# Rows of shifts in 3 transfers instead of 16, waves eight half units ahead instead of six, and the stacking of a group in five pieces

### What does this kernel compute?

```python
def _L1_attn_ref(x, Wq, Wk, Wv, Wo, bo):        # x: (8, 1024, 384), layer-normed
    H, HD, SCALE = 12, 32, 32 ** -0.5
    q = (x @ Wq.T).reshape(b, n, H, HD).transpose(0, 2, 1, 3)
    ...                                          # k and v alike
    scores = jnp.einsum('bhqd,bhkd->bhqk', q, k) * SCALE
    probs = jax.nn.softmax(scores, axis=-1)
    out = jnp.einsum('bhqk,bhkd->bhqd', probs, v)
    out = out.transpose(0, 2, 1, 3).reshape(b, n, c)
    return out @ Wo.T + bo
```

### What does the change do?

- `load_rows` issues 3 transfers for a block instead of 16. For this `shift` becomes a tile of 8 partitions (one for each half of the queries and head) by 128 queries, which VectorE writes with 4 small operations of 8 x 32 instead of one of 128 x 32.
- `AHEAD` goes from 6 to 8. The row loads of a block are now issued in even units, one unit earlier in the program than before.
- `stack` is cut into five pieces, one in each of five successive units: two of six transfers for the queries, two of six for the keys, one for the values. Each piece waits only for what it copies, and the first for the last reading of the scores (`exp_ready`) in place of the last weighing (`pv_ready`). The pieces come ahead of the row load of the same unit; those of a group begin in units 0, 8 and 16 in place of 2, 12 and 18.

```diff
-    AHEAD = 6
+    AHEAD = 8
...
-    ROWS = 16 * 4 * (P // ROW)
-    TURN = 3
+    ROWS = 16 * 3
+    TURN = 2 + P // ROW
+    PIECES = 4
...
-        shift = N.sb("shift", [P, ROW], F16)
+        shift = N.sb("shift", [2 * HG, P], F16)
...
-            def stack(m, g):
+            def stack(m, g, piece):
                 e = g % 2
-                if in_prologue(m):
-                    sp.wait_ge(lo_staged, 4 * g + 4)
+                units_before = IU * (m - 1) + IU // GROUPS * (g + 1)
+                if piece == PIECES:
+                    wait_both(sp, (v_staged, 6 * m + 2 * g + 2), (pv_ready, 2 * units_before))
+                    sp.dma_start(v[g][:, :, :], vstaged[:, :, :]).then_inc(stacked[g], 16)
+                    return
+                part = piece // 2
+                if piece == 0:
+                    wait_both(sp, (exp_ready, FILLS * units_before), (lo_staged, 12 * m + 4 * g + 2))
                 else:
-                    wait_both(sp, (lo_staged, 12 * m + 4 * g + 4), (v_staged, 6 * m + 2 * g + 2))
-
-                wait(sp, pv_ready, 2 * (IU * (m - 1) + IU // GROUPS * (g + 1)))
-                for h in range(HG):
+                    sp.wait_ge(lo_staged, 12 * m + 4 * g + 2 * part + 2)
+                dst, parts = ((qst, (0, 1, 0)), (kst, (0, 0, 1)))[part]
+                for h in range(piece % 2 * HG // 2, (piece % 2 + 1) * HG // 2):
...
             def load_rows(b, x):
                 sp.wait_ge(turned, TURN * (BLOCKS * b + x + 1))
                 g, q0 = x // 4, x % 4 * QUERIES
-                for a in range(P // ROW):
-                    for w in range(2):
-                        for h0, h1, at in ((0, HG - 1, HG - 1), (HG - 1, HG, 0)):
-                            q = q0 + w * P + a * ROW
-                            sp.dma_start(qst[g][at * HEAD:at * HEAD + 1, h0:h1, q:q + ROW],
-                                         shift[a * ROW + w * HG + h0:a * ROW + w * HG + h1, :]
-                                         ).then_inc(row_loaded[x % 2], 16)
+                for w in range(2):
+                    q = q0 + w * P
+                    sp.dma_start(qst[g][3 * HEAD:3 * HEAD + 1, 0:HG - 1, q:q + P],
+                                 shift[w * HG:w * HG + HG - 1, :]).then_inc(row_loaded[x % 2], 16)
+                sp.dma_start(qst[g][0:1, HG - 1, q0:q0 + QUERIES], shift[HG - 1:2 * HG:HG, :]
+                             ).then_inc(row_loaded[x % 2], 16)
...
             def unit(b, u, qkv=True):
-                if u == 2 and not in_prologue(b):
-                    stack(b, 2)
-                if u % 2 and has_wave(b, 2 * u - 1):
-                    load_rows(*((b, (u + 1) // 2) if u < IU - 1 else (b + 1, 0)))
-                if u == 12 and qkv:
-                    stack(b + 1, 0)
-                if u == 18 and qkv:
-                    stack(b + 1, 1)
+                if u <= PIECES and not in_prologue(b):
+                    stack(b, 2, u)
+                if 8 <= u <= 8 + PIECES and qkv:
+                    stack(b + 1, 0, u - 8)
+                if 16 <= u <= 16 + PIECES and qkv:
+                    stack(b + 1, 1, u - 16)
+                if u % 2 == 0 and has_wave(b, 2 * u - 1):
+                    load_rows(*((b, u // 2 + 1) if u < IU - 2 else (b + 1, 0)))
...
-                    nc.vector.tensor_scalar(shift[:, :], top_turned[:, :], -1.0, None, ALU.mult
-                                            ).then_inc(turned, 1)
+                    for a in range(P // ROW):
+                        nc.vector.tensor_scalar(shift[:, a * ROW:(a + 1) * ROW],
+                                                top_turned[a * ROW:a * ROW + 2 * HG, :], -1.0, None, ALU.mult
+                                                ).then_inc(turned, 1)
```

More of the change, by code:

```diff
@@ L731, in load_r @@
                 sp.dma_start(xr[:, :, :], image_tile(x_in, b)).then_inc(r_loaded, 16)
-            def stack(m, g):
+            def stack(m, g, piece):
                 e = g % 2
-                if in_prologue(m):
-                    sp.wait_ge(lo_staged, 4 * g + 4)
-                else:
-                    wait_both(sp, (lo_staged, 12 * m + 4 * g + 4), (v_staged, 6 * m + 2 * g + 2))
-                wait(sp, pv_ready, 2 * (IU * (m - 1) + IU // GROUPS * (g + 1)))
-                for h in range(HG):
+                units_before = IU * (m - 1) + IU // GROUPS * (g + 1)
[6 more added lines that the diff above has]
+                    wait_both(sp, (exp_ready, FILLS * units_before), (lo_staged, 12 * m + 4 * g + 2))
+                else:
+                    sp.wait_ge(lo_staged, 12 * m + 4 * g + 2 * part + 2)
+                dst, parts = ((qst, (0, 1, 0)), (kst, (0, 0, 1)))[part]
+                for h in range(piece % 2 * HG // 2, (piece % 2 + 1) * HG // 2):
                     low, high = [r for r in range(4) if r != h and r != (0 if h == HG - 1 else HG - 1)]
[L743 to L750, removed]
+                    for r, s in zip((h, low, high), parts):
+                        sp.dma_start(dst[g][r * HEAD:(r + 1) * HEAD, h, :],
+                                     staged[e][part][s][h * HEAD:(h + 1) * HEAD, :]
+                                     ).then_inc(stacked[g], 16)
             def load_rows(b, x):
@@ L768, in prologue @@
                 sp.dma_start(bo[:, :], b_o).then_inc(c_loaded, 16)
-                stack(0, 0)
-                stack(0, 1)
+                for piece in range(PIECES + 1):
+                    stack(0, 0, piece)
+                for piece in range(PIECES + 1):
+                    stack(0, 1, piece)
                 sp.wait_ge(w_low, 4)
@@ L775, in prologue @@
                 load_rows(0, 0)
-                stack(0, 2)
+                for piece in range(PIECES + 1):
+                    stack(0, 2, piece)
             def unit(b, u, qkv=True):
-                if u == 2 and not in_prologue(b):
-                    stack(b, 2)
-                if u % 2 and has_wave(b, 2 * u - 1):
-                    load_rows(*((b, (u + 1) // 2) if u < IU - 1 else (b + 1, 0)))
-                if u == 12 and qkv:
-                    stack(b + 1, 0)
-                if u == 18 and qkv:
-                    stack(b + 1, 1)
+                if u <= PIECES and not in_prologue(b):
[6 more added lines that the diff above has]
+                    load_rows(*((b, u // 2 + 1) if u < IU - 2 else (b + 1, 0)))
             def epilogue(b):
```

### Where does the old version spend its time?

The page is one execution under the profiler, slowest core; times in us unless marked ns, Lnnn a source line. Parts: engine busy times, 40 slices in busy tenths (PEclk is TensorE's granted clock), DMA queues, the critical chain, the costliest instruction groups (busy, mean ns, idle before and its releaser), DMA issues. The chain is left out here.

```text
span 3761.4 us, 65040 instructions
## 1 busy us (share of the span) xinstructions
PE 2824.3 (75%) x23600; PEld 1366.2 (36%) x23600; DVE 1778.2 (47%) x2072; ACT 1586.8 (42%) x2582; POOL 1369.0 (36%) x1096
## 2 busy tenths in 40 slices
PE   5997566776776767667667666767666599999999
PEld 4553223333332433333333333334222244444444
DVE  6763454545546445445545545544443233333332
ACT  3231244454444435435445444444433344444443
POOL 2231244544444445445445445544444211110110
PEclk9898768888888888888888888888887799999999
DMA  3331301001101002000110110100100211111000
GB/s 120 114 125 70 121 23 41 24 24 55 43 12 64 24 24 75 23 24 24 65 34 24 52 28 19 57 24 24 57 1 1 84 34 34 34 33 31 22 30 34
DMA packets 96285, 164.49 MB, mean 44 GB/s; under 512 B 41217, under 2 KB 45118, under 8 KB 94974
## 3 DMA queue, kind: packets, MB, share of 16 engines
q1 hardware_dynamic: 95998, 160.66, 13.7%
HBM read 59.13 MB, written 37.75 MB: 26 GB/s over the span
## 5 line engine op out<-in xcount | busy, mean ns | idle before, releaser
L1350 POOL TENSOR_TENSOR b_pair<-b_ex 128x512 f32<-128x512 f32 x768 | 973.7, 1294 | 1247.6 <-ACT b_ex L1226 1246.2
L1062 DVE TENSOR_REDUCE b_mxp<-b_mx 128x4 f32<-128x2048 f32 x384 | 877.7, 2286 | 1128.1 <-PE b_mx L915 1128.1
L1226 ACT ACTIVATE b_ex<-b_st 128x512 f32<-128x512 f32 x1536 | 867.1, 596 | 1252.3 <-PE b_st L899 1239.9
L899 PE MATMUL b_st<-b_qst,b_kst 97*128 97x256 f16 (+1 forms) x3072 | 616.5, 311 | 739.2 <-DMA b_qst<-b_shift 650.9
L899 PEld LDWEIGHTS b_st<-b_qst,b_kst 97*128 97x128 f16 (+1 forms) x3072 | 260.4, 106 | 1106.9 <-issue 639.9
L932 PE MATMUL b_pv<-b_ex,b_v 128*32 128x256 f32 x6144 | 451.4, 415 | 0.0
L1516 PE MATMUL c_hid<-c_z,c_wi 128*128 128x512 f16 x1728 | 406.2, 381 | 11.3 <-DVE c_z L1588 11.3
L1531 PE MATMUL c_acc<-c_gs,c_wo 128*128 128x512 f16 x1728 | 404.0, 379 | 0.0
L1595 DVE TENSOR_TENSOR c_gs<-c_g,c_gs 128x512 f16<-128x512 f32 x192 | 132.8, 692 | 482.2 <-ACT c_gs L1668 482.2
L1664 ACT ACTIVATE c_g<-c_hid,c_bias 128x512 f32<-128x512 f32 x192 | 131.4, 684 | 363.2 <-PE c_hid L1516 363.1
L940 PE MATMUL b_pv<-b_pair,b_ones 128*32 128x256 f32 x3072 | 252.3, 403 | 0.8 <-POOL b_pair L1350 0.8
(11 more groups left out here) (162 smaller groups left out, 2630.0 us busy)
## 6 DMA issues: line engine op xcount, KB each, us to landing
a_x<-in_x SPq DMA_DIRECT2D x8, 1536.0 KB, 6.4
a_ob<-a_x SPq DMA_DIRECT2D x8, 1536.0 KB, 7.1
after_conv<-a_ob SPq DMA_DIRECT2D x24, 512.0 KB, 2.6
b_xl<-after_conv SPq DMA_DIRECT2D x8, 1536.0 KB, 6.9
b_qst<-b_staged0q SPq DMA_DIRECT2D x192, 64.0 KB, 2.0
b_kst<-b_staged0k SPq DMA_DIRECT2D x192, 64.0 KB, 2.0
b_v<-b_vstaged SPq DMA_DIRECT2D x24, 512.0 KB, 3.6
b_xr<-after_conv SPq DMA_DIRECT2D x8, 1536.0 KB, 6.9
```

The source lines that it names most:

```text
L899: last = nc.tensor.matmul(st[n % NST][:, j * QUERIES:(j + 1) * QUERIES], kst[g][0:depth, s, kt * P:(kt + 1) * P], qst[g][0:depth, s, q0:q0 ...
L1062: nc.vector.reduce_max(mxp[x % 2][:, w // 2, :, w % 2], mx[:, :, :], AX_X).then_inc(mx_taken, 1)
L1226: nc.scalar.activation(ex[u % 2][e][s][:, :], st[n % NST][:, :], ACT.Exp, scale=SCALE).then_inc(exp_ready, 1)
L1350: nc.gpsimd.tensor_tensor(pair[u % 2][s][:, :], ex[u % 2][0][s][:, :], ex[u % 2][1][s][:, :], ALU.add).then_inc(pair_ready, 1)
```

### How long did it take before?

| what | value |
|---|---|
| median of 3 runs | 3753.39 us (3748.05 to 3753.74) |
| the profiled execution | 3763.35 us, its span 3761.4 us |
| busy share of the span | PE 75%, DVE 47%, ACT 42%, POOL 36% |
| mean granted TensorE clock | 0.868 of full speed |
| first and last score matmul (L899) | at 477.5 and 2919.2 us of the span |

### Faster or slower?

The edit saved 20.1% of the run time.

The changed kernel takes 3001.67 us (median of 4 runs, 2994.43 to 3010.64) against 3753.56 us (the median of the kernel before with its profiled execution counted in): a ratio of 0.7995, with a 95% interval of 0.7965 to 0.8026. 752 us are gone, a fifth of the kernel.

What follows compares the result with a forecast made beforehand. The prediction took TensorE, held up by late rows, as the bound: 650.9 us of waits and 180 us of clock, together 830 us, leave 2,920 us; 40 us given back makes 2,960 us, range 2,870 to 3,090.

Steps and rivals of the forecast that it cites:

- The main cause: At each block's first scores, TensorE waits for late rows; three transfers instead of sixteen take all 650.9 us off.
- The lead of the waves: Before a block's scores: waves eight halves ahead finish its maxima two halves, nearly 8 us, earlier; four halves are available.
- The strongest way to end slower: On the in-order queue, an unmet piece makes rows a block late: 1,120 us instead of 650.9, about 4,220; slower 0.03.
- The sum: Whole kernel: 830 us off leaves 2,920 us; 40 us given back makes 2,960 us.
- Waits: TensorE's row waits: 650.9 us off; about 5 us an image, 40 in all, back for GpSimd, VectorE and ScalarE.
- The clock: In the half unit behind each wait: 95 halves about 1.9 us shorter if TensorE no longer idles, 180 us.

### Why was the prediction right, and where its terms were off?

The forecast was 2,960 us, within 2,870 to 3,090; the changed kernel took 3001.67 us, against 3753.56 before.

**The main cause, as forecast: SyncE issued the rows of a block for too long.** The prediction was that TensorE loses 650.9 us in 95 waits for shift rows because sixteen transfers are issued one behind the other, and that with three the rows come in time. The wait fell to 0.3 us in the changed kernel. The three transfers are issued in 2.1 us; the sixteen took 10.3 us in the trace of before, of the 11.5 us from the shift to the scores (the prediction counted 9.6 us, from the transfers of a stack). With the three transfers alone put into the kernel before, it took 3071.5 us, 0.8201 of the time: 18.0 of the 20.05% that the change gives. The sixteen carry 0.1 or 0.2 KB each, the three 0.5 or 0.8 KB, and by their shapes both carry the same 2 KB a block, so it is the number of issues that counted here: the 64 KB transfers of a stack occupy the queue just as long, 0.6 us each. The Trainium skill, "Perfetto Trace Analysis", section "DMA Optimizations", says, with HBM bandwidth in view, that DMAs below 2 KB have significant overhead per transfer and that batching them can help much. This case agrees that batching helps, but not on that ground: these copies stay on the chip, a 64 KB transfer cost the queue the same 0.6 us as a small one, and the DMA engines themselves were only 12% busy in the stage before.

**The lead of the waves was given a part that it didn't need.** The prediction let the rows use the four half units that eight waves ahead leave. With six ahead again, the rest as changed, the kernel took 0.7998 of the time before against 0.7995, and waited 6.2 us for rows in all. The lead is no idle idea: alone, with sixteen transfers, it brought the time to 0.8658, and with sixteen transfers put back into the changed kernel, lead and pieces kept, the time was 0.8176, higher by 1.8% of the time before. So 18.0% is what the three transfers bring where nothing else has been done, and 1.8% what they add last. Each part cures the same wait, and once the transfers are three, two half units are enough.

**The pieces help; they don't hold the rows up.** The strongest way to end slower was a piece whose unmet wait holds the queue and the rows behind it. That didn't happen: the rows were waited for 0.3 us in all. The opposite was measured: with a group stacked in one go, 25 transfers in a row, the changed kernel took 0.8188 of the time before, 72 us more, and waited 44.4 us for rows, all of it in two blocks of an image behind a stack.

**The sum: 793 us forecast, 752 us measured.** Three terms:

- Waits: 650.9 us were taken off and 40 us given back, for waits on GpSimd, VectorE and ScalarE that the long wait had covered. TensorE's idle time in the stage fell by 599 us, so that 52 us came back. The waits of TensorE, first in the kernel before, then in the changed one (line, releaser, us, times, longest), show where:

```profile
PE b_st L899 <- ACT b_ex L1226: 77.6, 136, 3.3
...
PE b_mx L915 <- DVE b_mxp L1062: 11.1, 14, 2.0
```

```profile
PE b_st L903 <- ACT b_ex L1232: 83.1, 135, 3.3
...
PE b_mx L919 <- DVE b_mxp L1066: 32.4, 25, 2.5
PE b_st L903 <- issue: 20.4, 10, 3.4
```

  The wait of the waves (b_mx) for VectorE grew by 21 us, that of the scores (b_st) for ScalarE by 5.5; GpSimd gave none. In the kernel before, the scores had no wait called "issue", in which the profile shows nothing that the engine waited for. In the changed one all 20.4 us of it stand at the five turns of the loop over images, 3.3 to 3.4 us ahead of the first scores and 0.5 to 0.9 us a little later, where the wait for rows stood before; the prediction hadn't thought of it. Writing the loop out took this wait away and shortened that unit from 16.1 to 10.4 us, but left the kernel's time at 0.7996 of before, with other units longer.
- The clock: in the half unit read for the forecast, behind a wait, TensorE ran at a clock of 0.60 and took 5.84 us instead of some 4; forecast were 95 such halves, 1.9 us shorter each, 180 us. Measured: the busy time for the same matmuls fell by 152 us. It fell where it was forecast: over the 96 blocks of the two traces TensorE's busy time in the first half unit sank from 5.49 to 3.92 us on average, 151 us in all, and in the other three halves of a block by less than 1 us in sum. But this is the term that was most off, by 28 us. It took all 95 halves to gain as much as the one read, and eleven gained nothing. Five stand behind the turn of the loop, where the granted clock is still 0.50. The other six stand in the second block of images 1 to 6, where the wait was only 0.7 to 0.9 us and the clock was 1.00 already, as here in the kernel before:

```profile
1117.71 0.39 PE L899 MATMUL b_st<-b_qst,b_kst 97*128 97x256 f16 x2 [0.85 <-DMA b_qst<-b_shift]
```

```profile
core 0: us, PE busy (x) PEld busy (x) DVE busy (x) ACT busy (x) POOL busy (x), PEclk, DMA share, GB/s
1117.71:1121.96 4.25, 3.78 (x39) 1.70 (x39) 2.45 (x3) 3.32 (x5) 0.37 (x1) 1.00 0.45 108
```

  The other 84 gained 1.8 us each, which is what the half read and the one behind it differ by (5.84 and 4.03 us); the forecast put it at 1.9. The Trainium skill, "Perfetto Trace Analysis", section "Matmul Optimizations", says that the matmul engine scales its power with its use, so that matmuls should run back to back. The trace agrees as far as the clock goes: 1.00 in the half units of the changed kernel without a wait, 0.60 behind a wait of 7 us in the kernel before.
- The rest of the kernel, outside the attention, took the same time within 2 us in both traces (1316 us before, 1315 us after).

### What carries over to other kernels?

A queue that issues in order is an engine like any other: add up what it issues in a block (here sixteen times 0.64 us) and compare that with the time from the data's being ready to its use, before giving the data more lead. Many small transfers and one long burst of other transfers are the same fault: merging the first brought 18.0% here, and cutting up the second 1.9% on top. Cures of the same wait don't add up, so say beside which others a share was measured: the same merging was worth 1.8% once the lead was longer and the burst cut up. When a wait of the busiest engine goes, count the clock too: 152 of the 751 us that the attention stage lost here came from matmuls that ran at a higher granted clock. And read it behind each wait before counting it: behind six of the seven waits of 0.7 to 0.9 us in the kernel before it was 1.00, so that nothing was to be gained there.

### What was not expected of the hardware?

- A jump back in the program cost TensorE 3.4 us of "issue", and the half unit behind it ran at a clock of 0.50; yet the same instructions without the jump took as long in all (0.7996 of the time before against 0.7995, with room for some 12 us), with units of 8.01 us instead of 7.85.
- A transfer of 0.1 to 0.2 KB occupied the issuing queue for 0.64 us (sixteen in 10.3 us), one of 64 KB for 0.6 us (three in 1.79 us): the size made no difference.
- SyncE's own jump back took 5.6 to 6.2 us in the kernels that issue sixteen row transfers a block and 0.3 us in those that issue three. Fewer issues in a loop shortened more than the issuing; why isn't settled.
